# Attention heads: the inverse sums go to HBM in 16-byte runs, and VectorE reads the returned rows with a stride

## The chip, the cores and the metric

The kernel runs on one core of a Trainium2 chip. The metric is the device time of one execution in microseconds. Besides timed runs there is one execution taken with the hardware profiler; the rows below are from that one.

## The reference

The network is a chain of four graph layers on `x` (8 batches, 1024 nodes, 64 channels), each with a layer norm and ReLU before it and a residual after it. The third layer is graph attention, and its first part is eight heads:

```python
def gat_layer(x, graph, W, b):
    h = x @ W
    s = jnp.einsum('bnd,bmd->bnm', h, h) * graph
    s = jnp.where(s == 0.0, NEG_INF, s)
    a = jax.nn.softmax(s, axis=2)
    return jnp.einsum('bnm,bmd->bnd', a, h) + b
heads = jax.vmap(lambda W, b: gat_layer(flow_x, graph, W, b))(Wh, bh)
```

The division by the sum of a softmax row is what the change is about.

## The kernel before

`heads` (from L952) makes 64 passes, one for each batch and head. In a pass the 1024 rows of scores are taken in eight tiles of 128 rows, j = 0 to 7. For each tile TensorE makes the scores (`scores`), VectorE multiplies them by the graph (`multiply`, L914), finds zeros (L919) and masks (`mask`, L924), ScalarE takes exponents and leaves the row sums in `sums` (L937), TensorE turns the tile and ScalarE copies it to SBUF as `prob_t` (`keep_turned`). TensorE then multiplies the turned tiles by the values into `o_ps` (`mix_values`), 512 rows of scores (a half) at a time; in `o_ps` the rows of scores lie along the free axis, 512 words, and the channels along the partitions.

So the sums come as [128 partitions, 4 tiles], and `o_ps` wants one factor for each of its 512 columns, the same in all partitions. That is done by a trip through HBM:

- `invert` (L932, VectorE) takes the reciprocals of four sums per partition: `rinv[:, slot, 4 * half:4 * half + 4]`.
- `spread` (L1030, SP) waits for `rinv_ok` (the reciprocals) and for `av_used` (the count of normalised halves), then writes the 128 x 4 words to `rinv_line[half]` in HBM, in the order j n, so that they lie as the columns of `o_ps` do (L1034). It waits for that DMA (`line_ok`), and starts a second one, which reads the line back into all 128 partitions of `rinv_rows[:, half]` (L1038).
- `normalise` (L1220, VectorE) waits for `av_ok` and for `rows_ok[half]`, and multiplies `o_ps` by `rinv_rows` into `o_norm` (L1224).
- TensorE then applies the head's weights to `o_norm` (`head_out`, L1019), and may start the next half in `o_ps`: `mix_values` waits for `av_used`.

The order on each engine is written out by hand. VectorE's loop runs j from 2 to 9 (9 and 8 stand for tiles 1 and 0 of the next pass). At j=2 it ends with `invert` for half 1 of the pass before; at j=3 it begins with `normalise` of half 0 of the pass before; at j=5 it ends with `invert` for half 0 of this pass; at j=7 it begins with `normalise` of half 1 of the pass before. SP's loop calls `spread` twice a pass: for half 1 (both semaphores, `av_used` reached by the normalise at j=3), then for half 0. So half 1 has the time from the normalise at j=3 to the one at j=7 for its trip, and half 0 the time from j=5 to j=3 of the next pass. Both halves share SP and its one DMA queue. After the loop there is one more `spread` for half 1 and both normalises.

Of the kernel before, what the change touches and what calls it, by code (L numbers as in the profile page):

```python
# [7 lines left out]
ALU = mybir.AluOpType  # L8
# [9 lines left out]
def wait_apart(eng, sem, value):  # L18

    eng.wait_ge(sem, value)  # L20
    eng.nop(nofuse=True)
# [22 lines left out]
def build_kernel(nc, x, adj, emb, l0_w, l0_b, l1_w, wh, bh, w_out, b_out, l3_w, out):  # L44
# [9 lines left out]
    with ExitStack() as whole:  # L54
        def sb(name, shape, dt=F32, ctx=whole):
            return ctx.enter_context(nc.sbuf_tensor(name, shape, dt))
# [23 lines left out]
        def sems(ctx, *names):  # L80
            return [ctx.enter_context(nc.semaphore(n)) for n in names]
# [870 lines left out]
        def heads(proj):  # L952
# [8 lines left out]
            with ExitStack() as ctx:  # L961
                att = Attention(ctx, "h", 2)
# [4 lines left out]
                o_norm = sb("o_norm", [P, 2, HN], ctx=ctx)  # L967
                rinv_rows = sb("rinv_rows", [P, 2, HN], ctx=ctx)
                rinv_line = nc.dram_tensor("rinv_line", (2, HN), F32, kind="Internal").ap()
# [5 lines left out]
                line_ok = sems(ctx, "line_ok0", "line_ok1")  # L975
# [54 lines left out]
                def spread(sp, slot, half, inverted, used, count):  # L1030

                    wait_apart(sp, att.rinv_ok, inverted)
                    wait_apart(sp, att.av_used, used)
                    sp.dma_start(rinv_line[half].rearrange("(j n) -> n j", j=4),  # L1034
                                 att.rinv[:, slot, 4 * half:4 * half + 4],
                                 allow_slow_non_contiguous=True).then_inc(line_ok[half], 16)
                    wait_apart(sp, line_ok[half], 16 * count)
                    sp.dma_start(rinv_rows[:, half], rinv_line[half].partition_broadcast(P)).then_inc(rows_ok[half], 16)  # L1038

                @block.sync  # L1040
                def _(sp):
                    sp.wait_ge(att.start_ok, 5)
                    sp.wait_ge(zeroed, 2)
                    with sp.Fori(0, PASSES // 2) as i:
                        for s in range(2):
                            p = 2 * i + s
                            spread(sp, 1 - s, 1, 2 * p + 1, 2 * p + 1, p + 1)
                            spread(sp, s, 0, 2 * p + 2, 2 * p + 1, p + 1)
                    p = PASSES
                    spread(sp, 1, 1, 2 * p + 1, 2 * p + 1, p + 1)  # L1050
                    sp.wait_ge(rows_ok[0], 16 * p + 1)
                    sp.wait_ge(rows_ok[1], 16 * p + 16)
# [167 lines left out]
                def normalise(v, p, half):  # L1220

                    v.wait_ge(att.av_ok, 2 * p + half + 1)
                    v.wait_ge(rows_ok[half], 16 * p + (16 if half else 1))
                    nc.vector.tensor_tensor(o_norm[:, half], att.o_ps[:], rinv_rows[:, half], ALU.mult)\  # L1224
                        .then_inc(att.av_used, 1)

                @block.vector
                def _(v):
# [12 lines left out]
                    with v.Fori(0, B) as b:  # L1241
                        for k in range(2):
                            v.wait_ge(xx_high, 2 * b + k + 3)
                            nc.vector.tensor_tensor(att.xx_l[:, (b + 1) % 2, halves(k)], misc[:],
                                                    att.xx_h[:, (b + 1) % 2, halves(k)].bitcast(F32), ALU.subtract)\
                                .then_inc(misc_used, 1)
                        with v.Fori(0, H // 2) as i:
                            for s in range(2):
                                p = H * b + 2 * i + s
                                at = base(b, i, s)  # L1250
                                for j in range(2, T + 2):
                                    g = T * p + j
                                    if j in (3, 7):
                                        normalise(v, p, j // 7)
                                    if j in (6, 7):
                                        u_low(v, 2 * p + j - 3, 1 - s, j - 6)
                                    att.multiply(v, j % T, g)
                                    att.mask(v, s if j <= T else 1 - s, (j - 1) % T, g - 1)
                                    att.find_zeros(v, j % T, g)
                                    if j == 2:  # L1260
                                        att.invert(v, 1 - s, 1, T * p)
                                    if j == 5:
                                        att.invert(v, s, 0, T * p + 4)
                    p, at = PASSES, xx_use(B)
                    att.invert(v, 1, 1, T * p)
                    for half in range(2):
                        normalise(v, p, half)
# [267 lines left out]
```

## Time and profile before

| | us |
|---|---|
| timed runs, median of 3 | 2949.4 (2948.88 to 2949.74) |
| profiled execution, its time | 2922.62 |
| profiled execution, its span | 2920.8 |
| TensorE busy in the span | 2562.4 (88%) |
| VectorE busy | 2330.1 (80%) |
| ScalarE busy | 1839.6 (63%) |
| GpSimd busy | 366.6 (13%) |

The busy share is an average over stages with different limits; the heads are the longest of them, about two thirds of the span. Idle time of an engine is given in the profile with what ended it. "DMA rinv_rows<-rinv_line" as the end of a wait is the second DMA of `spread`. SPq is SP's queue of instructions.

### The profile page before, as it was taken

What the parts mean: (1) busy time and instruction counts of PE and PEld (TensorE: products, weight loads), DVE (VectorE), ACT (ScalarE), POOL (GpSimd) and SP (SyncE); (2) the same over time, 40 slices, a digit from 0 to 9 for tenths busy, and PEclk for the clock granted to TensorE, in tenths of its full rate; (3) what the DMA queues carried; (4) which work ended last, traced back from release to release, by engine and by line L of the source; (5) the groups of instructions that cost most, each with busy time, mean ns of one, the idle gap of its engine ahead of it and who ended that gap; (6) DMA issues with size and microseconds to landing.
All of it is one profiled execution on the core that took longest, in us unless ns stands there. A gap on an engine that the chain in (4) does not pass through costs nothing. (4 is left out here: it accounts for less than half of the span.)

```text
span 2920.8 us, 43950 instructions
## 1 busy us (share of the span) xinstructions
PE 2562.4 (88%) x12742; PEld 1612.2 (55%) x12742; DVE 2330.1 (80%) x3670; ACT 1839.6 (63%) x3292; POOL 366.6 (13%) x388
## 2 busy tenths in 40 slices
PE   5989956789899889988989989998999997899588
PEld 4855535455555555555555555555655553455377
DVE  4257765789898888978979989998998896799822
ACT  4321132577687777866767777777877775677553
POOL 1000010211111111111111111111111111000100
PEclk9979978799999999999999999999999998899899
DMA  4000000011111111111111010111111111000001
GB/s 104 0 15 0 0 0 0 9 18 17 18 18 18 18 15 19 18 14 18 18 18 18 18 18 15 22 18 18 18 18 14 18 18 18 1 0 0 0 0 29
DMA packets 112988, 45.13 MB, mean 15 GB/s; under 512 B 93880, under 2 KB 95424, under 8 KB 112960
## 3 DMA queue, kind: packets, MB, share of 16 engines
q1 hardware_dynamic: 112960, 44.79, 10.6%
q8 instruction: 14, 0.23, 0.0%
q14 instruction: 14, 0.11, 0.0%
HBM read 42.41 MB, written 2.36 MB: 15 GB/s over the span
## 5 line engine op out<-in xcount | busy, mean ns | idle before, releaser
L937 ACT ACTIVATE scoreh<-scoreh,lowh 128x1024 f32<-128x1024 f32 x513 | 590.8, 1152 | 338.7 <-DVE lowh L924 338.7
L914 DVE TENSOR_TENSOR scoreh<-s_psh,adjs 128x1024 f32<-128x1024 f32 x514 | 627.2, 1220 | 50.3 <-PE s_psh L884 45.8
L924 DVE CUSTOM_DVE_ANT_0 scoreh<-scoreh,zeroh 128x1024 f32<-128x1024 f32 x513 | 652.5, 1272 | 0.0
L894 PE MATMUL turnedh<-ident,scoreh 128*128 128x128 f32 x4096 | 548.5, 278 | 57.8 <-ACT prob_th L947 57.5
L894 PEld LDWEIGHTS turnedh<-ident,scoreh 128*128 128x128 f32 x4096 | 477.6, 142 | 161.8 <-ACT prob_th L947 96.8
L947 ACT ACTIVATE prob_th<-turnedh 128x512 f32<-128x512 f32 x1024 | 549.7, 589 | 22.0 <-PE turnedh L894 21.8
L904 PE MATMUL o_psh<-prob_th,valuesh 128*64 128x512 f32 x2064 | 512.9, 619 | 46.9 <-DVE o_norm L1224 46.9
L883 PE MATMUL s_psh<-xx_hh,uh 128*128 (+1 forms) x1030 | 492.8, 478 | 1.4 <-DVE uh L1216 1.4
L884 PE MATMUL s_psh<-xx_lh,uh 128*128 (+1 forms) x1030 | 413.4, 401 | 0.0
L919 DVE TENSOR_SCALAR zeroh<-scoreh 128x1024 f32<-128x1024 f32 x514 | 359.0, 699 | 0.1
L883 PEld LDWEIGHTS s_psh<-xx_hh,uh 128*128 128x128 f32 x1030 | 198.6, 193 | 161.8 <-issue 127.4
L1159 POOL TENSOR_TENSOR cat<-cat,positive 128x512 f32<-128x512 f32 x130 | 166.5, 1281 | 948.6 <-ACT positive L1111 948.6
L904 PEld LDWEIGHTS o_psh<-prob_th,valuesh 128*64 128x64 f32 x2064 | 127.9, 139 | 246.0 <-issue 192.1
L884 PEld LDWEIGHTS s_psh<-xx_lh,uh 128*128 128x128 f32 x1030 | 199.4, 194 | 62.3 <-issue 33.1
L1019 PE MATMUL misch<-o_norm,w_now 128*128 128x512 f32 x260 | 150.3, 661 | 35.5 <-DVE o_norm L1224 35.5
L1224 DVE TENSOR_TENSOR o_norm<-o_psh,rinv_rows 128x512 f32<-128x512 f32 x130 | 87.4, 672 | 110.0 <-DMA rinv_rows<-rinv_line 108.3
L809 DVE SCALAR_TENSOR_TENSOR acc<-prod,emb_t,acc 128x128 f32<-128x128 f32 x448 | 121.5, 343 | 22.2 <-PE prod L736 22.2
L1102 ACT ACTIVATE uh<-misch 128x512 fp32r<-128x512 f32 x130 | 78.5, 604 | 70.8 <-PE misch L1012 70.8
L377 PE MATMUL turned<-ident,rows 128*128 128x128 f32 x320 | 49.2, 309 | 79.1 <-ACT rows L416 79.1
L1109 ACT ACTIVATE cat<-misch,w_now 128x512 f32<-128x512 f32 x130 | 89.6, 689 | 31.1 <-PE misch L1019 26.9
L937 ACT ACTIVATE scoreo<-scoreo,lowo 128x1024 f32<-128x1024 f32 x65 | 74.8, 1150 | 46.5 <-DVE lowo L924 45.4
L450 DVE TENSOR_TENSOR cols_l<-turned,cols_h 128x512 fp32r<-128x512 f32 x80 | 52.0, 686 | 59.0 <-ACT cols_h L424 58.8
(197 smaller groups left out, 3398.1 us busy)
## 6 DMA issues: line engine op xcount, KB each, us to landing
rinv_rows<-rinv_line SPq DMA_DIRECT2D x129, 256.0 KB, 4.8
adjs<-in_adj SPq DMA_DIRECT2D x8, 512.0 KB, 7.5
rinv_line<-rinvh SPq DMA_DIRECT2D x129, 2.0 KB, 10.5
res<-in_x SPq DMA_DIRECT2D x8, 256.0 KB, 4.9
out<-res SPq DMA_DIRECT2D x8, 256.0 KB, 2.6
w_heads<-in_L_gnn_Wh SPq DMA_DIRECT2D x2, 256.0 KB
w_rows<-in_L_gnn_weight SPq DMA_DIRECT2D x1, 512.0 KB, 4.9
w_rows<-in_L_gnn_weight SPq DMA_DIRECT2D x2, 256.0 KB, 5.6
```

The costliest lines, as they stand in the source:

```text
L809: ins = nc.vector.scalar_tensor_tensor(out=sums[:, d % 2], in0=src, scalar=weight, in1=sums[:, d % 2] if dd else res[:, t, bs], op0=ALU.mu ...
L883: nc.tensor.matmul(self.s_ps[j % 2][:, hs], rows, self.xx_h[:, xx, hs], start=True, stop=False)
L884: ins = nc.tensor.matmul(self.s_ps[j % 2][:, hs], rows, self.xx_l[:, xx, hs], start=False, stop=True)
L894: ins = nc.tensor.transpose(self.turned[k][:, m * P:(m + 1) * P], self.score[:, j % 4, c:c + P], ident[:])
L904: ins = nc.tensor.matmul(self.o_ps[(m % 2) * C:(m % 2 + 1) * C, :], self.values[:, slot, m, :], self.prob_t[:, half, m, :], start=(m < 2), ...
L914: nc.vector.tensor_tensor(self.score[:, j % 4, :], self.s_ps[j % 2][:], adjs[:, j, :], ALU.mult)\
L919: nc.vector.tensor_scalar(self.zero[:, j % 2, :], self.score[:, j % 4, :], 0.0, -NEG_INF, ALU.is_equal, ALU.mult).then_inc(self.zero_ok, 1)
L924: nc.vector.tensor_tensor_reduce(self.score[:, j % 4, :], self.score[:, j % 4, :], self.zero[:, j % 2, :], 1.0, 3.0e38, ALU.add, ALU.min, ...
L937: nc.scalar.activation(self.score[:, j % 4, :], self.score[:, j % 4, :], ACT.Exp, scale=-1.0, bias=self.low[:, slot, j:j + 1], accum_out=s ...
L947: nc.scalar.activation(self.prob_t[:, j // 4, 4 * k:4 * k + 4, (j % 4) * P:(j % 4 + 1) * P], self.turned[k][:].rearrange("p (m n) -> p m n ...
L1019: nc.tensor.matmul(misc[:], w_now[:, slot, 0:HID], o_norm[:, half], start=True, stop=True)\
L1159: nc.gpsimd.tensor_tensor(cat[:, halves(half)], cat[:, halves(half)], positive[:], ALU.add)\
```

## The change

The line in HBM is written in the order n j: the four words of a partition lie side by side, and the DMA is 128 runs of 16 bytes. The row that comes back is therefore in the order n j too. `normalise` reads it with a stride of four words, so that its 512 elements meet the columns of `o_ps`, which keep the order j n; `o_ps` and `o_norm` are read and written in the order they were. The second DMA, the waits and the order of work stay.

```diff
                     wait_apart(sp, att.rinv_ok, inverted)
                     wait_apart(sp, att.av_used, used)
-                    sp.dma_start(rinv_line[half].rearrange("(j n) -> n j", j=4),
-                                 att.rinv[:, slot, 4 * half:4 * half + 4],
-                                 allow_slow_non_contiguous=True).then_inc(line_ok[half], 16)
+                    sp.dma_start(rinv_line[half].rearrange("(n j) -> n j", j=4),
+                                 att.rinv[:, slot, 4 * half:4 * half + 4]).then_inc(line_ok[half], 16)
                     wait_apart(sp, line_ok[half], 16 * count)
                     sp.dma_start(rinv_rows[:, half], rinv_line[half].partition_broadcast(P)).then_inc(rows_ok[half], 16)
...
                     v.wait_ge(rows_ok[half], 16 * p + (16 if half else 1))
-                    nc.vector.tensor_tensor(o_norm[:, half], att.o_ps[:], rinv_rows[:, half], ALU.mult)\
+                    nc.vector.tensor_tensor(o_norm[:, half].rearrange("p (j n) -> p j n", j=4),
+                                            att.o_ps[:].rearrange("p (j n) -> p j n", j=4),
+                                            rinv_rows[:, half].rearrange("p (n j) -> p j n", j=4), ALU.mult)\
                         .then_inc(att.av_used, 1)
```

## Rows read from the trace of the kernel before

**Rows 1.** Page, busy us of each engine, share of the span, instructions.
```profile
PE 2562.4 (88%) x12742; PEld 1612.2 (55%) x12742; DVE 2330.1 (80%) x3670; ACT 1839.6 (63%) x3292; POOL 366.6 (13%) x388
```

**Rows 2.** Windows: stretch, length, busy of PE, PEld, DVE, ACT, POOL, clock, DMA share, GB/s.
```profile
541.90:2471.90 1930.00, 1766.76 (x9022) 1067.46 (x9022) 1720.18 (x2445) 1420.40 (x2576) 304.10 (x334) 0.97 0.14 18
...
1787.00:1952.00 165.00, 159.44 (x838) 96.75 (x836) 159.51 (x227) 131.11 (x239) 27.52 (x30) 1.00 0.15 19
```

**Rows 3.** Waits, 530 to 2475 us: total us, times, longest.
```profile
DVE o_norm L1224 <- DMA rinv_rows<-rinv_line: 108.3, 55, 14.1
...
DVE scoreh L914 <- PE s_psh L884: 43.6, 75, 2.1
```

**Rows 4.** Timeline of VectorE, line L1224: start us, us; in brackets the wait before.
```profile
2156.45 0.65 DVE L1224 TENSOR_TENSOR o_norm<-o_psh,rinv_rows 128x512 f32<-128x512 f32 x1
...
2174.39 0.69 DVE L1224 TENSOR_TENSOR o_norm<-o_psh,rinv_rows 128x512 f32<-128x512 f32 x1 [3.88 <-DMA rinv_rows<-rinv_line]
...
2187.61 0.66 DVE L1224 TENSOR_TENSOR o_norm<-o_psh,rinv_rows 128x512 f32<-128x512 f32 x1
...
2201.77 0.69 DVE L1224 TENSOR_TENSOR o_norm<-o_psh,rinv_rows 128x512 f32<-128x512 f32 x1
```

**Rows 5.** Timeline, 599 to 621 us: the two normalises and SP's DMA issues.
```profile
599.11 0.65 DVE L1224 TENSOR_TENSOR o_norm<-o_psh,rinv_rows 128x512 f32<-128x512 f32 x1
...
599.85 0.37 SPq L1034 DMA_DIRECT2D rinv_line<-rinvh  x1
...
608.41 0.33 SPq L1038 DMA_DIRECT2D rinv_rows<-rinv_line  x1
...
609.52 0.36 SPq L1034 DMA_DIRECT2D rinv_line<-rinvh  x1
...
619.68 0.69 DVE L1224 TENSOR_TENSOR o_norm<-o_psh,rinv_rows 128x512 f32<-128x512 f32 x1 [6.49 <-DMA rinv_rows<-rinv_line]
```

**Rows 6.** Timeline, 661 to 676 us: a pass with little wait.
```profile
661.27 0.36 SPq L1034 DMA_DIRECT2D rinv_line<-rinvh  x1
...
670.11 0.33 SPq L1038 DMA_DIRECT2D rinv_rows<-rinv_line  x1
...
674.98 0.69 DVE L1224 TENSOR_TENSOR o_norm<-o_psh,rinv_rows 128x512 f32<-128x512 f32 x1 [0.38 <-DMA rinv_rows<-rinv_line]
```

**Rows 7.** Windows of the pass of rows 5; the last two columns are DMA.
```profile
600.70:601.20 0.50, 0.50 (x3) 0.19 (x1) 0.50 (x2) 0.50 (x2) 0.42 (x1) 1.00 0.50 4
...
612.40:614.00 1.60, 1.60 (x12) 1.42 (x12) 0.79 (x3) 1.60 (x4) 0.24 (x1) 1.00 0.42 59
614.00:617.00 3.00, 1.53 (x11) 1.12 (x9) 0.00 (x0) 0.75 (x2) 0.00 (x0) 1.00 0.00 0
```

**Rows 8.** Page, DMA queue (packets, MB, share) and DMA issues (KB each, us to landing).
```profile
q1 hardware_dynamic: 112960, 44.79, 10.6%
...
rinv_line<-rinvh SPq DMA_DIRECT2D x129, 2.0 KB, 10.5
...
out<-res SPq DMA_DIRECT2D x8, 256.0 KB, 2.6
```

**Rows 9.** Groups by shape, VectorE: count, busy us, mean ns, idle before.
```profile
L914 DVE TENSOR_TENSOR scoreh<-s_psh,adjs 128x1024 f32<-128x1024 f32 x514 | 627.2, 1220 | 50.3 <-PE s_psh L884 45.8
...
L1224 DVE TENSOR_TENSOR o_norm<-o_psh,rinv_rows 128x512 f32<-128x512 f32 x130 | 87.4, 672 | 110.0 <-DMA rinv_rows<-rinv_line 108.3 <-PE o_psh L904 1.3
...
L1477 DVE TENSOR_TENSOR res<-res,proj 128x4096 f32<-128x4096 f32 x1 | 4.4, 4426 | 0.0
```

**Rows 10.** Timeline, 2457 to 2473 us: the chain after the last pass.
```profile
2457.89 0.36 SPq L1034 DMA_DIRECT2D rinv_line<-rinvh  x1
...
2468.69 0.33 SPq L1038 DMA_DIRECT2D rinv_rows<-rinv_line  x1
...
2471.92 0.69 DVE L1224 TENSOR_TENSOR o_norm<-o_psh,rinv_rows 128x512 f32<-128x512 f32 x1 [14.11 <-DMA rinv_rows<-rinv_line]
```

## The prediction

> **What bounds the kernel now.** I read the busy shares first. TensorE (PE) is busy for 88% of the span [rows 1], but the change touches only the stage of the heads, so I cut that stage out by windows. It runs from 541.9 to 2471.9 us, 1930 of the 2920.8 us, and in it TensorE is busy for 1767 us and VectorE (DVE) for 1720 us [rows 2]. Neither fills it. The second line of that group is a stretch of six passes in which both are busy 97% of the time: there the two engines share the bound. So the question is what interrupts them elsewhere, and the view of waits answers it. VectorE stands 108.3 us, in 55 waits, before `o_norm`, for the DMA that brings `rinv_rows`; the longest is 14.1 us [rows 3]. VectorE executes in order, so every mask and multiply behind that instruction stands too.
>
> The timeline shows the price of one such wait [rows 4]. VectorE normalises twice in a pass: N0 at j=3 for half 0, N1 at j=7 for half 1. From N1 to the next N0 it takes 13.22 us (2174.39 to 2187.61). From N0 to N1 it takes 14.16 us when nothing waits (2187.61 to 2201.77), and 17.94 us in the pass before, where N1 waited 3.88 us (2156.45 to 2174.39). The difference, 3.78 us, is the wait: it is paid in full and not given back afterwards. A pass without a wait is 14.16 + 13.22 = 27.38 us.
>
> **Why the rows come late.** One bad pass [rows 5]. N0 starts at 599.11. SP starts the small DMA into `rinv_line` 0.74 us later, at 599.85, because it waits for that N0 (`av_used`). It starts the DMA back at 608.41, so the small one took 8.56 us from issue to semaphore. N1 could have run at 599.11 + 14.1 = 613.2; it runs at 619.68, after 6.49 us of waiting, 11.27 us after the second issue. In between, at 609.52, SP starts the small DMA of the other half. In a good pass [rows 6] N1 starts 4.87 us after the issue at 670.11 and has waited only 0.38 us. So even a good chain, 0.74 + 8.8 + 4.9 us, is just over the 14.1 us that VectorE gives it.
>
> The windows with the DMA share tell what the 8.56 us consist of [rows 7]. The DMA engines are busy, at a share of 0.50, for about one half microsecond after 600.70; the rest is the wait for the completion of 512 writes of one word each. A transfer to HBM of 128 times more bytes, in runs of 256 bytes, lands in 2.6 us where this one takes 10.5 us in the median [rows 8]. The same group of windows shows the second trouble: the data of the DMA back has passed by 614, and yet N1 starts only at 619.68. Its completion stands behind the single-word writes of the other half, which were started 1.1 us after it.
>
> By the Trainium skill, "DMA: Bandwidth & Descriptors", section "Queues, rings and completion order", the semaphore update of a DMA lands only after every earlier write of that DMA engine; the 614 to 619.68 us of this trace agree with it.
>
> **The change, part by part.**
>
> 1. The small DMA: 128 writes of 16 bytes in place of 512 of 4. The whole program should show 112,960 - 129 x 384 = 63,424 packets on its queue [rows 8]. Its landing is bounded from above by today's 8.56 us, if the wait doesn't depend on the count, and from below by the 2.6 us of the store to HBM. I take about 4.2 us: 2.6 us plus a quarter of the 6.0 us above it. The stalls don't depend on the exact figure: the chain is 0.74 + 4.2 + 4.9 = 9.8 us against 14.1 us, and the rows come back before the other half's small DMA is started (10.4 us after N0, 599.11 to 609.52), so that the collision is gone too. Up to some 8 us of landing the good chain still just fits. The 54 waits inside the loop fall away: 108.3 - 14.1 = **94.2 us** gained.
>
> 2. The tail. After the last pass nothing covers the chain: the small DMA starts at 2457.89, the one back at 2468.69, N1 at 2471.92, which is the 14.11 us wait [rows 10]. Its first part shrinks from 10.8 to about 4.2 us: **6.6 us** gained. The rest of that wait stays.
>
> 3. The strided read. `o_norm` now reads `rinv_rows` at every fourth word, in four sweeps. It writes 512 elements as before, 130 times. No row of the trace shows a read that steps over words each time. The lower end is today's 672 ns [rows 9]; below that there is nothing, since no element is saved. The next row is the same operation with the same kinds of operands (one from PSUM, one from SBUF) on 1024 elements: 1220 ns, two steps per element of ours. The row of 4096 elements reads `proj` in pieces of 64 words from eight places and costs 4426 ns, no more per element than the others: a jump once in 64 words is free, which says nothing of one at every word. Four sweeps over the whole 2 KB line would be 2048 steps; on the line through 1220 and 4426 ns that is 1220 + 1024 x 1.044 = 2289 ns, the outer end. I take 1220 ns: one extra step per element is the nearest row to a read in which no word lies beside the one before. That is 0.548 us x 130 = 71.2 us. Some of it is hidden: in the first pass of each of the 8 batches VectorE waits for scores after N0 anyway (part of the 43.6 us in [rows 3]), which covers 8 x 0.55 = 4.4 us. The rest lies on VectorE, which is the bound of a pass without waits: **66.8 us** lost.
>
> By the Trainium skill, "Advanced Engine Details and Errata", section "Memory Cachelines", SBUF is read in lines of 16 bytes, and an access pattern that takes each element from another line pays a penalty; four words apart is just that. No run here shows it; it names no size, and without it the sum would be that of the first rival below.
>
> 4. SP's own work changes by nothing that anybody waits for: its issue of the small DMA takes 0.36 us, and half 0's chain has 27.4 - 10.4 us to run. What is queued behind VectorE's normalise is the multiply; when the stall goes, TensorE is the next to be late, but in the six-pass stretch [rows 2] it was busy 159.4 of 165 us, 26.5 of 27.4 us per pass, so it follows, and the more easily when a pass becomes 28.5 us.
>
> **Sum.** The profiled execution took 2922.6 us (span 2920.8). -94.2 - 6.6 + 66.8 = -34.0, so 2889 us on that footing. The timed runs have a median of 2949.4, 26.8 us more than the profiled one. A few more collisions of this kind [rows 5] would make that much (0.42 us per pass), and these would go as well; or it has another cause and stays. Nothing here decides it, so I carry half: 2949.4 - 34.0 - 13.4 = **2902 us**. Its own range is 2880 to 2925: 2889 if the excess goes, 2915 if it stays, and 10 us each way for what the landing and the hidden part may do.
>
> **Rivals.**
>
> - The strided read costs nothing: the 672 ns stay. For it: all jumps that the trace shows are free. Against it: none of them is at every word. Gain 100.8 us; 2949.4 - 100.8 = 2849, or 2822 with the excess gone; middle 2835.
> - The read costs more than the wait did. This is the mechanism on the other side: VectorE is in order and sets the pass, so each further nanosecond counts 126 times. It decides from 100.8 / 126 = 0.80 us above today's 672, that is at 1.47 us per instruction. At the outer end, 2289 ns, the loss is 1.617 x 126 = 204 us: 2949.4 + 103 = about 3050. Only that all four sweeps cost a full reading would make it so.
> - The landing doesn't shorten: the change doesn't do what it says. Runs of 16 bytes may complete no sooner than single words. Then all waits stay, and with the read at 1220 ns the time is 2949.4 + 66.8 = 3016; with a free read it stays at 2949. For it: the 8 us are waiting, not moving, and nothing in the trace varies the run length at this size. Against it: the 256-byte runs land in 2.6 us. By the Trainium skill, "DMA: Bandwidth & Descriptors", section "Specifications", transfers below 512 bytes are done by read-modify-write, which 16 bytes would not escape; by that rule each write keeps its price, and the count alone falls.
>
> **How the numbers follow.** Forecast 0.50; free read 0.34; landing unchanged 0.08 (0.05 slower, 0.03 the same); the read beyond 1.47 us 0.05; the rest, 0.03, is a partial gain that spends itself. The range from 2818 to 2925 takes in the forecast and the free read with either end of the excess, and leaves out the slow cases. Within 0.2% (6 us) counts as no change, as repeated runs here can tell no less. Faster 0.87, the same 0.04, slower 0.09.
>
> **What would show it.** The changed kernel should have 63,424 packets on its queue, `rinv_line` landing in 3 to 6 us, no wait of VectorE on `rinv_rows` above a few microseconds in sum but the tail's of about 7.5, and N0 to N1 of a steady 14.7 us. `o_norm` at 672 ns means the first rival, near 1220 the forecast, above 1470 a loss. I am wrong if `rinv_line` still lands in 8 us, or if VectorE, freed from this wait, stands as long for TensorE's scores.

## The result, and the profile after

The changed kernel takes 2843.9 us (2843.1 to 2848.0, four runs) against 2949.1 us of the kernel before beside it: ratio 0.965 [0.963, 0.967]. That is 105 us less; the forecast was 47 us less. The time lies inside the range, on its fast side, and close to where the rival of the free read put it (2835). The read is not free, though, so that rival is not what happened. Between the two profiled executions the difference is 79.5 us (2922.62 to 2843.11); the rest is the excess of the other runs of the kernel before, which the changed kernel does not have (experiment 3).

The page of the changed kernel: span, busy us of each engine, DMA queue (packets, MB, share), the two DMAs (KB each, median us to landing).
```profile
span 2841.1 us, 43950 instructions
PE 2533.8 (89%) x12742; PEld 1601.8 (56%) x12742; DVE 2358.5 (83%) x3670; ACT 1841.4 (65%) x3292; POOL 365.9 (13%) x388
q1 hardware_dynamic: 63424, 44.79, 7.8%
rinv_rows<-rinv_line SPq DMA_DIRECT2D x129, 256.0 KB, 4.0
rinv_line<-rinvh SPq DMA_DIRECT2D x129, 2.0 KB, 1.4
```
Against [rows 1, 8] the packets are the 63,424 that were worked out, and the small DMA lands in 1.4 us where it took 10.5 and where 4.2 was forecast. The waits of VectorE, 530 to 2410 us (total us, times, longest), answer to [rows 3]:
```profile
DVE scoreh L914 <- PE s_psh L884: 44.3, 72, 2.0
...
DVE o_norm L1223 <- DMA rinv_rows<-rinv_line: 6.4, 1, 6.4
```
All 54 waits inside the loop are gone; the tail's alone is left, and it fell from 14.1 to 6.4 us. Nothing took their place: the wait for scores was 43.6 us and is 44.3. The timeline shows the tail, which answers to [rows 10] (start, us; in brackets the wait before):
```profile
2382.17 0.32 SPq L1034 DMA_DIRECT2D rinv_line<-rinvh  x1
...
2384.81 0.32 SPq L1037 DMA_DIRECT2D rinv_rows<-rinv_line  x1
...
2388.46 1.07 DVE L1223 TENSOR_TENSOR o_norm<-o_psh,rinv_rows 128x512 f32<-128x512 f32 x1 [6.37 <-DMA rinv_rows<-rinv_line]
```
The groups by shape, VectorE (count, busy us, mean ns, idle before), give the price of the read, which answers to [rows 9]:
```profile
L924 DVE CUSTOM_DVE_ANT_0 scoreh<-scoreh,zeroh 128x1024 f32<-128x1024 f32 x513 | 637.7, 1243 | 0.0
...
L1223 DVE TENSOR_TENSOR o_norm<-o_psh,rinv_rows 128x512 f32<-128x512 f32 x130 | 141.2, 1086 | 7.7 <-DMA rinv_rows<-rinv_line 6.4 <-PE o_psh L904 1.3
```
The read went from 672 to 1086 ns, 414 ns more (548 were forecast). Over 130 that is 53.8 us of VectorE. How much of it reached the time is told by the two halves of a pass. VectorE's timeline, line L1223, with one later multiply:
```profile
2189.24 1.07 DVE L1223 TENSOR_TENSOR o_norm<-o_psh,rinv_rows 128x512 f32<-128x512 f32 x1
...
2203.22 1.08 DVE L1223 TENSOR_TENSOR o_norm<-o_psh,rinv_rows 128x512 f32<-128x512 f32 x1
...
2216.85 1.08 DVE L1223 TENSOR_TENSOR o_norm<-o_psh,rinv_rows 128x512 f32<-128x512 f32 x1
...
2224.06 1.23 DVE L914 TENSOR_TENSOR scoreh<-s_psh,adjs 128x1024 f32<-128x1024 f32 x1 [0.37 <-PE s_psh L884]
```
From N1 (2203.22) to N0 it now takes 13.63 us, 0.41 more than the 13.22 of [rows 4]: that half pays the longer read in full. From N0 (2189.24) to N1 it takes 13.98 us, 0.18 *less* than 14.16: that half pays nothing. The last line shows why. After N0 at 2216.85, VectorE soon stands again, for TensorE's scores. So windows of the two halves, changed kernel (length, busy us of PE, PEld, DVE, ACT, POOL, clock, DMA share, GB/s); the last row is the whole stage, which answers to the first of [rows 2]:
```profile
2189.24:2203.22 13.98, 13.98 (x77) 9.16 (x76) 13.55 (x20) 12.22 (x23) 3.26 (x4) 1.00 0.10 20
...
2203.22:2216.85 13.63, 12.72 (x68) 7.14 (x65) 13.57 (x21) 9.79 (x19) 1.29 (x1) 1.00 0.09 18
...
533.80:2388.50 1854.70, 1742.94 (x9022) 1060.54 (x9022) 1748.52 (x2446) 1422.15 (x2576) 302.21 (x334) 0.99 0.09 18
```
From N0 to N1 TensorE is busy without a gap, 13.98 of 13.98 us, at a granted clock of 1.00 (2.4 GHz), and VectorE has 0.43 us to spare. From N1 to N0 VectorE is the full one, 13.57 of 13.63 us, and TensorE waits. The same windows of the kernel before show that this stood there already (N0 to N1 first):
```profile
2187.61:2201.77 14.16, 14.16 (x79) 9.38 (x78) 13.59 (x21) 12.40 (x23) 3.32 (x4) 1.00 0.12 19
...
2174.39:2187.61 13.22, 10.56 (x48) 5.03 (x49) 13.16 (x19) 8.12 (x15) 1.28 (x1) 1.00 0.24 20
```
(Some matmul records of the second stretch are missing: 48 where the changed kernel has 68; only the first row is read.) A pass does not have one bounding engine but two, one in each half, and the mean over a pass that the prediction used, 26.5 of 27.4 us [rows 2], hides it.

### The profile page after: what moved, and what is told of

Read it like the earlier page. It is cut to its first block and busy times, and to the rows that moved or that the text cites. A ratio compares the mean times of both kernels' runs of the same rounds, so it can differ in the third digit from the quotient of the medians.

```text
span 2841.1 us, 43950 instructions
## 1 busy us (share of the span) xinstructions
PE 2533.8 (89%) x12742; PEld 1601.8 (56%) x12742; DVE 2358.5 (83%) x3670; ACT 1841.4 (65%) x3292; POOL 365.9 (13%) x388
## 2 busy tenths in 40 slices
DMA packets 63452, 45.13 MB, mean 16 GB/s; under 512 B 44344, under 2 KB 45888, under 8 KB 63424
## 3 DMA queue, kind: packets, MB, share of 16 engines
q1 hardware_dynamic: 63424, 44.79, 7.8%
## 5 line engine op out<-in xcount | busy, mean ns | idle before, releaser
L924 DVE CUSTOM_DVE_ANT_0 scoreh<-scoreh,zeroh 128x1024 f32<-128x1024 f32 x513 | 637.7, 1243 | 0.0
L904 PE MATMUL o_psh<-prob_th,valuesh 128*64 128x512 f32 x2064 | 500.5, 606 | 0.1
L1223 DVE TENSOR_TENSOR o_norm<-o_psh,rinv_rows 128x512 f32<-128x512 f32 x130 | 141.2, 1086 | 7.7 <-DMA rinv_rows<-rinv_line 6.4
L937 ACT ACTIVATE scoreo<-scoreo,lowo 128x1024 f32<-128x1024 f32 x65 | 74.7, 1150 | 47.4 <-DVE lowo L924 46.3
```

The source lines that it names most:

```text
L904: ins = nc.tensor.matmul(self.o_ps[(m % 2) * C:(m % 2 + 1) * C, :], self.values[:, slot, m, :], self.prob_t[:, half, m, :], start=(m < 2), ...
L924: nc.vector.tensor_tensor_reduce(self.score[:, j % 4, :], self.score[:, j % 4, :], self.zero[:, j % 2, :], 1.0, 3.0e38, ALU.add, ALU.min, ...
L937: nc.scalar.activation(self.score[:, j % 4, :], self.score[:, j % 4, :], ACT.Exp, scale=-1.0, bias=self.low[:, slot, j:j + 1], accum_out=s ...
L1223: nc.vector.tensor_tensor(o_norm[:, half].rearrange("p (j n) -> p j n", j=4), att.o_ps[:].rearrange("p (j n) -> p j n", j=4), rinv_rows[:, ...
```

## The experiments

Two theories after the result. **Theory A**: all waits go, and the read's 0.41 us is paid in the half that VectorE sets, N1 to N0, and hidden in the other by TensorE. **Rival B**: the read is paid at nearly every one of 130 places, as the prediction had it (some 52 us), and the waits were worth far more than [rows 3] shows. A third question is why 128 runs land sooner: fewer writes, longer writes, or something else. Times are compared with the kernel before on the same chip. That kernel's median was 2949, 2891, 2923, 2890, 2892 and 2945 us beside the different sets of runs, and why it moves is a question of its own. `e5` to `e8` and `e13` to `e15` are one profiled execution each; the others have four runs or more.

**1. The runs without the stride** (`e1`, and again as `e10` with the changed kernel, `e9`, beside it). VectorE reads the returned row contiguously.
```diff
-                    sp.dma_start(rinv_line[half].rearrange("(j n) -> n j", j=4),
-                                 att.rinv[:, slot, 4 * half:4 * half + 4],
-                                 allow_slow_non_contiguous=True).then_inc(line_ok[half], 16)
+                    sp.dma_start(rinv_line[half].rearrange("(n j) -> n j", j=4),
+                                 att.rinv[:, slot, 4 * half:4 * half + 4]).then_inc(line_ok[half], 16)
```


> 16-byte runs to HBM, but the contiguous read of before; the factors meet the wrong columns, so the output is not the reference's. Theory: the wait on the returned rows goes as in the changed kernel, o_norm falls back from 1086 to 672 ns, and only the half of that which lies after N1 is seen (N1 to N0 13.62 to 13.22 us, N0 to N1 stays near 14.0, since the scores of j=5 set it): 64 x 0.4 = 26 us under the changed kernel, 2818 us. Rival, the strided read is paid in full at both places: 130 x 0.414 = 54 us, 2790 us. Rival, it is paid nowhere: 2844 us.

> The changed kernel once more, on the same chip as the next three. Theory: 2844 us within 5 us wherever it runs, since it has no wait on the rows that could vary, while the kernel before varies between 2887 and 2950 with its waits. Rival: it varies as much as the kernel before.

> 16-byte runs with the contiguous read (factors meet the wrong columns), now on the same chip as the changed kernel. Theory: 26 to 30 us under the changed kernel (64 x 0.40 us after N1 and the 8 batch boundaries), nothing between N0 and N1, where TensorE's scores of j=5 set the pace: 2814 to 2818 us. Rival, full price of the read: 54 us, 2790 us.

`e1` took 2813.2 us, 0.973 [0.971, 0.976]. In the set with `e9`, the changed kernel took 2841.3 us, 0.983 [0.981, 0.985], and `e10` 2809.6 us, 0.972 [0.970, 0.974]. The stride costs 31.7 us, not 54. Windows of `e10`: first N0 to N1, then N1 to N0.
```profile
956.38:970.37 13.99, 13.99 (x77) 9.16 (x76) 13.51 (x21) 12.20 (x23) 3.26 (x4) 1.00 0.12 23
...
943.17:956.38 13.21, 12.72 (x67) 7.15 (x65) 13.15 (x20) 9.78 (x19) 1.28 (x1) 1.00 0.08 17
```
The first is as long as with the stride (13.98), the second 0.42 us shorter. What sets the first shows in VectorE's timeline of `e10`, in the same stretch: N0 and the third multiply after it.
```profile
956.38 0.65 DVE L1223 TENSOR_TENSOR o_norm<-o_psh,rinv_rows 128x512 f32<-128x512 f32 x1
...
963.58 1.23 DVE L914 TENSOR_TENSOR scoreh<-s_psh,adjs 128x1024 f32<-128x1024 f32 x1 [0.40 <-PE s_psh L884]
```
With the stride or without it, this multiply waits for TensorE's scores and starts 7.2 us after N0 (2216.85 to 2224.06 in the changed kernel, 956.38 to 963.58 here). It does so in all 64 passes: the median is 7.21 us in `e10` and 7.22 in `e9`. With the starts of all 130 `o_norm` this can be added up for the whole stage (from the timelines of VectorE):

| stretches | `e9` minus `e10`: the stride alone | before minus `e10`: the waits alone |
|---|---|---|
| 64 from N1 to N0 | 26.6 us; each 0.39 to 0.46 | 2.9 us |
| 65 from N0 to N1 | 7.7 us; median 0.01, four of 1.36 to 1.74 | 106.9 us |
| stage | 34.3 us | 109.8 us |

Theory A holds, and B falls. The four longer stretches, 6.3 us together, lie at the first pass of a batch (passes 0, 8, 48 and 56), and they differ by TensorE's clock. Windows of pass 48, N0 to N1, in `e9`, then in `e10` and in `e1`, which is the same kernel as `e10`:
```profile
1928.54:1945.11 16.57, 15.36 (x66) 9.72 (x67) 13.60 (x20) 11.76 (x22) 1.71 (x2) 0.80 0.09 17
```
```profile
1906.59:1921.53 14.94, 14.10 (x66) 8.80 (x67) 13.30 (x20) 11.61 (x22) 1.71 (x2) 0.89 0.15 19
```
```profile
1910.52:1927.03 16.51, 15.67 (x66) 9.76 (x67) 13.23 (x21) 11.78 (x22) 1.70 (x2) 0.79 0.14 17
```
The mean granted clock is 0.80 in `e9` and 0.89 in `e10`: part of the stretch ran at the lower level, 1.2 GHz, and in these four that part is about twice as long in `e9`. In the other four first passes the two kernels agree (within 0.17 us). `e1` has no stride, and its four stretches are 16.1 to 16.5 us long, near those of `e9`. So these 6.3 us are no price of the read; of the 34.3 us some 28 are left for it.

Of the 109.8 us in the last column, 102.6 are VectorE's idle time before `o_norm` (110.0 in the kernel before, 7.4 in `e10`). The other 7.2 are spread over many stretches, and where they come from is not shown.

The masks run quicker with the stride, 1243 ns in the mean against 1272 in `e10`, as in the kernel before. The whole of that lies between N0 and N1, and it is why VectorE's idle time there hardly shrinks (0.48 us in `e10`, 0.43 with the stride); why they run quicker is open.

**2. The stride without the runs** (`e2`): the single words stay, `o_norm` reads at every fourth word.
```diff
-                    nc.vector.tensor_tensor(o_norm[:, half], att.o_ps[:], rinv_rows[:, half], ALU.mult)\
+                    nc.vector.tensor_tensor(o_norm[:, half].rearrange("p (j n) -> p j n", j=4),
+                                            att.o_ps[:].rearrange("p (j n) -> p j n", j=4),
+                                            rinv_rows[:, half].rearrange("p (n j) -> p j n", j=4), ALU.mult)\
```


> Single words to HBM as before, but the strided read of the changed kernel; the factors meet the wrong columns, so the output is not the reference's. Theory: small DMA lands in 8 to 11 us, the waits on the returned rows stay at 90 us or more, and the read adds 26 us (after N1 only) to 54 us: 2975 to 3003 us. Rival, the waits swallow the longer read: 2949 us. Rival, the waits shrink by themselves because the longer pass gives the rows more time: below 2949 us.

2942.3 us, 1.018 [1.016, 1.021]. Its groups by shape:
```profile
L1224 DVE TENSOR_TENSOR o_norm<-o_psh,rinv_rows 128x512 f32<-128x512 f32 x130 | 140.5, 1081 | 104.7 <-DMA rinv_rows<-rinv_line 102.4 <-PE o_psh L904 1.3
```
The read keeps its price, and the waits stay at 102.4 us. The time is below the 2975 to 3003 us that were expected from a kernel before of 2949 us; beside these runs it took 2891. The 51.5 us over the kernel before look like the full price at 130 places, but they mix two things, since that kernel's waits differ from execution to execution (3, below). Against the profiled execution of the kernel before, whose waits are nearly as many (108.3), the stage is 23.5 us longer: 23.9 from N1 to N0 (median 0.39), -0.4 from N0 to N1. That is Theory A again.

**3. The kernel before, again** (`e5`, `e15`, no edit): is the excess of the timed runs over the profiled one made of the same waits?

> The kernel of before once more, unchanged, for a second profile: its timed runs take 2949 us where the profiled execution took 2922.6. Theory: the 26.8 us are more or longer waits on the returned rows, so in an execution of 2945 to 2950 us the sum of these waits is 27 us higher than 108.3, and all other sums of waits agree within a few us. Rival: the excess lies elsewhere (the clock, another stage), and the waits on the rows are 108 us again.

> The kernel of before, unchanged, for the profile of one more execution. It has been timed at 2949, 2923, 2912 and 2890 us beside different runs. Theory: the time moves with the sum of the waits on the returned rows (108.3 us at 2922.6, 105.6 at 2912.4; without them it would be about 2815), so an execution of 2890 us should show some 80 us of them. Rival: the waits are 105 us again, and the difference lies in another stage.

2912.4 and 2959.9 us. The waits of VectorE in `e5`, and then in `e15`:
```profile
DVE o_norm L1224 <- DMA rinv_rows<-rinv_line: 105.6, 55, 14.1
```
```profile
DVE o_norm L1224 <- DMA rinv_rows<-rinv_line: 143.2, 60, 14.6
```
From the execution of 2922.6 us with 108.3 us of waits to this one of 2959.9 with 143.2, the waits grew by 34.9 us and the time by 37.3. So longer waits on the rows make this kernel slower. They are not more collisions, though. In the trace of [rows 5], in `e5` and in `e15` alike, the rows of half 1 land late (6.8 us or more after their issue) in the same 17 of 64 passes. In `e15` these 17 waits sum to 86.1 us, against 74.1; the waits in the other passes sum to 42.5, against 20.4, and there the small DMA itself lands later (9.13 us from its issue to that of the DMA back, in the median, against 8.79).

The waits are not the whole of it either. `e5` is 10.2 us faster than the execution of 2922.6 us, with only 2.7 us less of waits: its first `o_norm` comes 8.1 us earlier (533.9 us, not 542.0), before any of these waits, and between 500 and 545 us its mean granted clock is 0.66, not 0.54. `e5` was to test an execution of 2945 to 2950 us and didn't meet one. That the excess of 26.8 us was of waits is therefore likely, from `e15`, but not shown. Without the waits the time stands still: 2843.9 and 2841.3 us for the changed kernel in two sets. Of an execution at 2890 us, where the change gains 49 us and not 105 (`e9`), there is no trace.

**4. Keep the two chains apart, change nothing else** (`e3`): in the kernel before, SP issues half 0's small DMA only when half 1's rows have landed.
```diff
                             spread(sp, 1 - s, 1, 2 * p + 1, 2 * p + 1, p + 1)
+                            wait_apart(sp, rows_ok[1], 16 * p + 16)
                             spread(sp, s, 0, 2 * p + 2, 2 * p + 1, p + 1)
```


> Kernel of before with one more wait: SP starts the small DMA of half 0 only when the rows of half 1 have landed. Theory that the large waits (2 to 7 us) come from the rows' completion standing behind the other half's single-word writes: none above 1.5 us is left at N1; half 0 starts 4 us later and comes up to 1 us late at N0 instead, so about 64 x 0.9 = 58 us of waits in place of 94 or more, and 2880 to 2915 us. Rival, the second DMA is slow by itself now and then: waits of 5 to 7 us stay at N1 and the time is 2949 us or more.

2843.0 us, 0.983 [0.981, 0.985]: this one line gains what the whole change does (`e9` has the same ratio, in another set), and more than was expected of it (2880 to 2915 us). Waits of VectorE in `e3`:
```profile
DVE o_norm L1225 <- DMA rinv_rows<-rinv_line: 47.4, 61, 13.7
```
The small DMA still lands in 8.3 us (10.5 before), so 60 waits are left, but all in the loop but one are at most 1.51 us (33.7 us together). No rows land later than 5.2 us after their issue. So the large waits of [rows 5] need the other half's single words in flight, as the prediction read it. The Trainium skill, "DMA: Bandwidth & Descriptors", section "Queues, rings and completion order", lets a semaphore's write land only after every earlier write of that DMA engine, across its queues; that the large waits go when the two DMAs are kept apart agrees with it.

The words in flight are not enough, however. In the good pass of [rows 6] they are started as soon after the rows (0.82 us) as in the bad one (1.11 us):
```profile
670.93 0.36 SPq L1034 DMA_DIRECT2D rinv_line<-rinvh  x1
```
In both, the 4-byte packets run while the last packets of the rows do, from 3.8 to 4.7 us after the issue of the rows in the good pass and from 4.0 to 4.9 in the bad one; the rows land 4.84 us after it in the one and 11.25 in the other. Which passes are late is regular: every third one, from pass 2 to 38 and from 54 to 63, in four executions (before, `e2`, `e5`, `e15`); with a quarter of the words (`e6`), every seventh from 11 to 46. What picks them is open.

**5. Why the runs land sooner.** Five kernels, one execution each, vary what is written, and read back the same 2 KB line; in all but `e6` the writes go to another buffer than the one that is read back. `e6` writes 128 words side by side; `e7` 512 runs of 16 bytes; `e8`, `e14` and `e13` write 512 words that stand 64, 32 and 16 bytes apart. Target and source of their small DMA, in this order:
```diff
+ e6   rinv_line[half].rearrange("(j n) -> n j", j=4)[:, 0:1], att.rinv[:, slot, 4 * half:4 * half + 1]
+ e7   rinv_four[half].rearrange("(k n j) -> n k j", k=4, j=4), ones[:, 0:16].rearrange("p (k j) -> p k j", k=4)
+ e8   rinv_wide[half].rearrange("(j n w) -> n j w", j=4, w=16)[:, :, 0], att.rinv[:, slot, 4 * half:4 * half + 4]
+ e14  rinv_wide[half].rearrange("(j n w) -> n j w", j=4, w=8)[:, :, 0], att.rinv[:, slot, 4 * half:4 * half + 4]
+ e13  rinv_wide[half].rearrange("(j n w) -> n j w", j=4, w=4)[:, :, 0], att.rinv[:, slot, 4 * half:4 * half + 4]
```


> Kernel of before, but the small DMA writes only the sums of one tile in four: 128 single words of 4 bytes side by side; the rest of the line is ones, so three quarters of the rows stay without division. Theory that the number of writes sets the landing: 1.4 to 2.6 us, as for 128 runs of 16 bytes. Rival, the size of a write sets it: 8 us as before.

> Kernel of before, but the small DMA writes 512 runs of 16 bytes (ones, 8 KB) to another line, and the line read back holds ones, so no division is done. Theory that the number of writes sets the landing: 8 to 11 us as for 512 words. Rival, the size of a write sets it: 1.4 to 2.6 us.

> Kernel of before, but the 512 single words go to places 64 bytes apart in another buffer, and the line read back holds ones, so no division is done. If words that lie side by side hold each other up, the landing falls from 8.5 to under 4 us. If the number of writes sets it, it stays at 8 to 11 us.

> 512 single words 16 bytes apart in another buffer (the line read back holds ones, so no division is done). If writes to the same 64 bytes hold each other up one by one, four of them do here and the landing is a quarter of the way from 2.2 us (64 bytes apart) to 8.3 us (side by side): 2.5 to 4 us. If only words in the same 16 bytes matter, it is 2.2 us; if a wider stretch does, 8 us.

> The same with the words 32 bytes apart: two writes in each 64 bytes. By the theory of 64-byte stretches 2.2 to 3 us; by that of a wider stretch near 8 us.

The row of the small DMA on the pages of `e6`, `e7`, `e8` and `e13` (KB each, median us to landing):
```profile
rinv_line<-rinvh SPq DMA_DIRECT2D x129, 0.5 KB, 8.0
```
```profile
rinv_four<-ones SPq DMA_DIRECT2D x129, 8.0 KB, 2.8
```
```profile
rinv_wide<-rinvh SPq DMA_DIRECT2D x129, 2.0 KB, 2.2
```
```profile
rinv_wide<-rinvh SPq DMA_DIRECT2D x129, 2.0 KB, 2.7
```

| kernel | writes x bytes | writes in 64 bytes of HBM | landing, us | time, us |
|---|---|---|---|---|
| before | 512 x 4 | 16 | 8.6 [rows 5], median 10.5; 8.3 in `e3` | 2922.8 and 2892.0 beside these |
| `e6` | 128 x 4 | 16 | 8.0 | 2837.0 |
| `e7` | 512 x 16 | 4 | 2.8 | 2816.6 |
| `e13` | 512 x 4 | 4 | 2.7 | 2812.9 |
| `e14` | 512 x 4 | 2 | 2.1 | 2809.9 |
| `e8` | 512 x 4 | 1 | 2.2 | 2810.4 |
| after | 128 x 16 | 4 | 1.4 | 2843.1 (profiled) |

A quarter of the count leaves 8.0 us; four times the length at the same count, or the same words spread out, bring 2.1 to 2.8 us. So neither the count nor the size of a write makes the 8 us: writes to neighbouring words of HBM hold each other up. The count tells among the quick ones (1.4 us for 128 runs of 16 bytes, 2.8 for 512). The other buffer is no rival, as far as reading and writing at one time go: in `e3` no rows are being read while the single words are written, and these land in 8.3 us. That words side by side in a buffer which is never read back land as late was not tried. By the Trainium skill ("DMA: Bandwidth & Descriptors", section "Specifications"), transfers below 512 bytes are done by read-modify-write; that holds for the words of `e13` and of the kernel before alike, so by itself it does not tell 2.7 us from 8.6. Whether the stretch in which writes disturb each other has 16 or more bytes is open: 16 bytes apart costs 0.5 us more than 32, and 8 apart was not tried.

**6. Let another engine pay for the stride** (`e4`): in the changed kernel ScalarE copies the row into column order, and VectorE reads that contiguously.
```diff
+                    a.wait_ge(rows_ok[half], wanted)
+                    nc.scalar.activation(rinv_cols[:, half].rearrange("p (j n) -> p j n", j=4),
+                                         rinv_rows[:, half].rearrange("p (n j) -> p j n", j=4), ACT.Copy)\
...
-                    nc.vector.tensor_tensor(o_norm[:, half], att.o_ps[:], rinv_rows[:, half], ALU.mult)\
+                    nc.vector.tensor_tensor(o_norm[:, half], att.o_ps[:], rinv_cols[:, half], ALU.mult)\
```


> Changed kernel, but ScalarE puts the returned row in column order (128 copies of 128x512 with the stride) into a second buffer, and VectorE reads that contiguously. Theory: o_norm is 672 ns again and the copies (0.6 to 1.0 us each) fit in ScalarE's 265 us of waiting for masks: 2818 us. Rival, ScalarE's turned tiles come later and TensorE and VectorE with them: 128 x 0.6 = 77 us less what is hidden, 2844 us or more.

2901.7 us, 1.003 [1.002, 1.004]: the whole gain is lost, as the rival had it. Groups by shape of ScalarE in `e4`, and its waits of VectorE:
```profile
L947 ACT ACTIVATE prob_th<-turnedh 128x512 f32<-128x512 f32 x1024 | 551.8, 592 | 18.0 <-PE turnedh L894 12.9
...
L1122 ACT ACTIVATE rinv_cols<-rinv_rows 128x512 f32<-128x512 f32 x130 | 149.4, 1149 | 0.0
```
```profile
DVE o_norm L1237 <- ACT rinv_cols L1122: 110.9, 122, 7.3
```
VectorE now stands for ScalarE instead, 0.9 us in the mean, at 122 places. The copy takes its turn on ScalarE between exponents and other copies, and it costs 1149 ns where a contiguous read of the same shape takes 592 (that one is from PSUM, not SBUF).

**7. Another way to the same row** (`e11`, `e12`). Both gather the single words into one SBUF partition, in column order. `e11` spreads them from there to all partitions; `e12` first writes the 2 KB to HBM as one line, and spreads that. VectorE reads contiguously, in the order of the columns. The edit of `e12`:
```diff
-                    sp.dma_start(rinv_line[half].rearrange("(j n) -> n j", j=4),
-                                 att.rinv[:, slot, 4 * half:4 * half + 4],
-                                 allow_slow_non_contiguous=True).then_inc(line_ok[half], 16)
+                    for j in range(4):
+                        sp.dma_start(rinv_flat[0:1, half, j * P:(j + 1) * P],
+                                     att.rinv[:, slot, 4 * half + j:4 * half + j + 1],
+                                     allow_slow_non_contiguous=True).then_inc(flat_ok[half], 16)
+                    wait_apart(sp, flat_ok[half], 64 * count)
+                    sp.dma_start(rinv_line[half].rearrange("(o x) -> o x", o=1), rinv_flat[0:1, half]).then_inc(line_ok[half], 16)
```


> Kernel of before, but the line lies in one partition of SBUF: four DMAs of 128 single words each go to SBUF instead of HBM, in column order, and the second DMA reads that partition 128 times; the read of VectorE is contiguous. Theory: single words are slow only in HBM, so they land within 3 to 4 us (four issues of 0.36 us), no wait on the rows is left, and the time is that of 16-byte runs with a contiguous read, 2814 us. Rival: 256 KB out of a single partition come slowly, the rows land in 10 us or more, and waits at N1 return: 2850 us or more.

> As the run before it, with one hop more: single words into one partition of SBUF, from there the whole 2 KB line to HBM, and from HBM into all partitions. Theory: 3 to 4 us, 2 us and 4 us make 0.74 + 10 us, under the 14 us between N0 and N1; no waits, contiguous read, 2814 us, under both kernels. Rival: a third DMA of 2 us and the queue of SP push the chain over 14 us, and waits return: above 2844 us.

`e11`: 3014.8 us, 1.043 [1.041, 1.045]. Its page (DMA queue, then the two DMAs):
```profile
q1 hardware_dynamic: 119152, 44.82, 39.0%
...
rinv_rows<-rinv_line SPq DMA_DIRECT2D x129, 256.0 KB, 11.9
rinv_line<-rinvh SPq DMA_DIRECT2D x516, 0.5 KB, 2.1
```
The single words land in SBUF in 2.1 us, but reading one partition 128 times takes 11.9 us, where the read of the same 2 KB from HBM takes 4.0 after the change; VectorE waits 204 us. `e12` avoids that: **2812.8 us, 0.973 [0.971, 0.975]**, 28 us below the changed kernel in the same set, and so below both kernels. Its timeline of SP and of VectorE's normalise in one pass:
```profile
566.13 0.65 DVE L1229 TENSOR_TENSOR o_norm<-o_psh,rinv_rows 128x512 f32<-128x512 f32 x1
...
566.87 2.43 SPq L1037 DMA_DIRECT2D rinv_flat<-rinvh  x4
...
570.77 0.24 SPq L1041 DMA_DIRECT2D rinv_line<-rinv_flat  x1
...
571.96 0.34 SPq L1043 DMA_DIRECT2D rinv_rows<-rinv_line  x1
...
580.12 0.68 DVE L1229 TENSOR_TENSOR o_norm<-o_psh,rinv_rows 128x512 f32<-128x512 f32 x1
```
The chain has a step more, but the DMA back is issued 5.83 us after N0, with 8.16 us left to N1; in the loop no wait is left, and the read is 666 ns. It pays in the tail: 8.6 us of waiting there, against 6.1 in `e9`.

## Why the prediction missed

**Steps 1 and 2, the waits: right.** 94.2 + 6.6 us were forecast; the idle time before `o_norm` fell by 102.6 us, and the stage, with nothing but the waits taken out, by 109.8 (before minus `e10`). The count of packets came out exactly, the tail's wait at 6.4 us (7.5 forecast). The reason given for the shorter landing was wrong: not a quarter of the count makes it (`e6`, 8.0 us) but writes that do not crowd the same stretch of HBM. It did no harm, since the landing of 1.4 us is far below the 8 us that the sum could bear. The account of the collision was half the story: single words started 1.1 us after the rows are needed for a late landing, but most passes have them and are on time.

**Step 3, the strided read: this one failed.** "The rest lies on VectorE, which is the bound of a pass without waits: 66.8 us lost." The instruction was mis-sized, 414 ns more instead of 548: over the 122 places that the prediction charged, that is 51 us instead of 67. What weighs as much, it is not paid at 122 places but at the 64 that follow N1, with 26.6 us. The other half adds 7.7 us, of which 6.3 are of the clock and not of the read: 34.3 us in sum. After N0 TensorE sets the pace: the third multiply waits for its scores and starts 7.2 us after N0, whatever the read takes. The prediction saw such cover in eight first passes only. It had the wait for scores before it, 75 times [rows 3], and the 14.16 us from N0 to N1 [rows 4]; a window over that half would have shown TensorE busy for all of it.

**The excess of the timed runs: half, by choice.** 26.8 us above the profiled execution, of which half was carried, for want of anything that decided it. The change took all of it: another 13.4 us. Longer waits on the rows are the likely cause (`e15`: 34.9 us more waiting, 37.3 us more time), but not the further collisions that the prediction named: their number is the same.

In sum the forecast of -47.4 and the measured -105.2 us differ by 57.8: 32.5 from the read, 13.4 from the excess, 9.0 from the stage without its waits, and about 3 for all else. In that rest the beginning of the stage (533.8 us, not 541.9) is worth 8 us one way, by no merit of the change, since the kernel before began it at 533.9 in `e5`; what follows the stage took 4 us more. That the time fell near the rival of the free read is luck: a smaller loss and the whole excess added up to nearly what a free read with half the excess would have given.

**Rivals.** The free read came nearest by its number and is refuted by its row (1086 ns). The read beyond 1.47 us and the unchanged landing did not occur. That VectorE would then stand for scores in place of the rows did not happen either (44.3 us against 43.6).

## What to carry to other kernels

An instruction that grows costs time only in the stretches that its engine sets: before the price is multiplied by the count, cut a pass at its own fixed points and look, in each piece, which engine has no gap (97% for two engines over a pass was nearly one full engine in each half, and not the same one). A scatter of words to HBM is judged by its landing, not by its bytes; the fastest cure here that keeps the result was the one that leaves the reader's order alone (`e12`). When a completion is late, look also at what was issued just after it: one added wait (`e3`) gave as much as the new layout.

## What was not expected of the hardware

- Single words to HBM side by side land in 8.0 us when there are 128 (`e6`) and in 8.3 to 8.6 when there are 512 (`e3`, [rows 5]); the same 512 words 32 bytes apart land in 2.1 us, and 128 words into one SBUF partition in 2.0 to 2.1 us.
- A read of 512 words at every fourth word costs VectorE 1086 ns instead of 672 (0.81 ns per element more), and ScalarE 1149 where its contiguous read, from PSUM, takes 592. The Trainium skill, "Advanced Engine Details and Errata", section "Memory Cachelines", announces a penalty for an access that changes its 16-byte line with each element; VectorE's row agrees, and gives its size for this stride; ScalarE's agrees as far as a read from PSUM compares.
- 256 KB read from one SBUF partition over and over land in 11.9 us, and the queue's share of the DMA engines is 39.0% there (10.6% in the kernel before, 7.8% in the changed one).
- Where single words to HBM are in flight behind the rows, most rows land on time all the same (5.2 us or less after their issue), and those of every third pass, over two stretches of passes, after 7.0 to 11.4 us (the kernel before, experiment 4).
